# First attention: how far position scores run ahead of content scores, from four heads to five

## The chip, the cores and the metric

The kernel runs on one core of a Trainium2 chip. A core has five engines with an instruction queue each: TensorE (PE, products of matrices; PEld is its loading of weights), VectorE (DVE), ScalarE (ACT), GpSimd (POOL) and SyncE (SP), which here only issues DMA transfers. They wait for each other by semaphores. The metric is the device time of one execution in microseconds, lower is better; a time given is the median of several runs.

## What is computed

Eight sequences of 512 tokens and 128 features pass through four layers: attention with relative positions (16 heads of 8 features), a layer of eight experts with a small attention before it, causal attention (16 heads of 64), and one routed expert. The change lies in the first:

```python
content = jnp.einsum('bihd,bjhd->bhij', q + u_bias, k)
pos = jnp.einsum('bihd,jhd->bhij', q + v_bias, p)
pos = _relative_shift(pos)
attn = jax.nn.softmax((content + pos) * scale, axis=-1)
head = jnp.einsum('bhij,bjhd->bihd', attn, v).reshape(B, S, Dm)
return head @ Wo + bo
```

`_relative_shift` pads the 512x512 position scores of a head with a column of zeros and reads them again with another row length.

## The kernel before

One loop of eight turns (`nc.Fori(0, B)`) handles a sequence each; all engines meet at its end. The last layer (`routed_...`, L329 to L412) of one sequence is woven into the start of the next one's first attention.

**A head in the first attention.** `a_position` on TensorE (L983) computes the position scores of head h for one block of 128 tokens, four blocks to a head, into PSUM banks 2 and 3. Blocks 0 and 2 are copied out by VectorE (L726), blocks 1 and 3 by ScalarE (L553), into one of two buffers `posb` (in the trace `s_c`). SyncE writes the buffer to `scratch` in HBM (L423, 1026 KB) and reads it back shifted (L431, 1024 KB) into one of four slots (`ta`, `vl`, and two in `s_m_w`). Content scores come from `a_content` (L992, banks 0 and 1). VectorE adds them to the slot's rows and takes the minimum (`a_least`, L736), GpSimd negates and subtracts (`a_less`, L477), TensorE transposes (`a_turned`, L1001), ScalarE takes exponentials (`a_exp`, L560). After each group of four heads `a_values` (L1013) multiplies by v, and `a_by_token` (L1025) turns the result.

**Rows of the array.** `quadrant(h)` is partitions 32(h mod 4) to 32(h mod 4)+31. Both products of head h read their operands there, so h mod 4 also names the group of 32 rows of TensorE's array that they use. The stacks of a group of four heads are made by L973 (TensorE), L545 and L542 (ScalarE), L469 and L471 (GpSimd), L718 and L715 (VectorE).

**The order.** TensorE, ScalarE and VectorE each have a loop of steps, numbered s, from -LEAD on. TensorE's is

```python
for s_ in range(-LEAD, AH_ + 2):
    for u in range(2):
        for i in (2 * u, 2 * u + 1):
            if 0 <= s_ < AH_:
                a_content(s_, i)
            if s_ + LEAD < AH_:
                a_position(s_ + LEAD, i)
        for i in (2 * u, 2 * u + 1):
            if 0 <= s_ - 1 < AH_:
                a_turned(s_ - 1, i)
```

so step s computes content of head s, positions of head s+LEAD and transposes of head s-1. With LEAD = 4 the first two use the same row group. Group sums stand in steps 5, 9, 13 and 17.

**The waits around it.** The copy of head h's positions waits for the write of head h-2 (two buffers). SyncE's order is W(0), W(1), R(0), W(2), R(1), W(3), ... with W(h) the write and R(h) the read of head h; R(h) waits for W(h) to have landed and, from head 4 on, for the transposes of head h-4, which free its slot. The first steps carry work of the routed layer at places counted from -LEAD: two products L386 in each of the first two, L396 in the third. The products, copies and stacks for groups 1 to 3 stand at fixed steps (-3, -1, 1 on TensorE and ScalarE; -3, 0, 2 on VectorE).

Of the kernel before, what the change touches and what calls it, by code (L numbers as in the profile page):

```python
# [24 lines left out]
HG = AH_ // G  # L25
RING = 5
SLOTS = 4
LEAD = 4
UNIT = NB
A_SCALE = ADH ** -0.5  # L30

# [42 lines left out]
def build(nc, ins, out):  # L74
    ctx = ExitStack()
    with ctx:
# [276 lines left out]
        def routed_copy(act):  # L353
            act.wait_ge(sem["d_xt_pe"], n())
            act.activation(ot[:], bank(0), ACT.Copy).then_inc(sem["d_xt_act"], 1)  # L355
# [15 lines left out]
        def routed_exp(act):  # L371
            act.wait_ge(sem["r_dve"], n(1))
            act.activation(gate[:, 1, :, :], gate[:, 1, :, :], ACT.Exp).then_inc(sem["r_exp_act"], 1)
# [38 lines left out]
        with nc.Fori(0, B) as b:  # L412
            with nc.Block(no_gpsimd_drain=True) as block:
# [111 lines left out]
                def _(act):  # L525
# [9 lines left out]
                    def a_evacuate(g, w):  # L535

                        act.wait_ge(sem["a_q_pe"], n(2 * g + w))
                        if g:
                            act.wait_ge(sem["a_stack_dve"], n(2 * g - 2 + w))
                        source = bank((5 if w else 6) if g == 0 else 7)  # L540
                        if w:
                            act.activation(q32[:, 2, :], source, ACT.Identity, bias=k["a_bk"][:, g:g + 1]).then_inc(sem["a_q_act"], 1)  # L542
                        else:
                            for i, bias in enumerate((bqu, bqv)):
                                act.activation(q32[:, i, :], source, ACT.Identity, bias=bias[:, g:g + 1], scale=-A_SCALE  # L545
                                               ).then_inc(sem["a_q_act"], 1)

                    def a_position(h, i):

                        act.wait_ge(sem["a_pos_pe"], n(UNIT * h + i))  # L550
                        if h >= 2:
                            act.wait_ge(sem["a_write%d" % (h % 2)], 16 * (h // 2))
                        act.activation(posb[:, h % 2, i, 1:S + 1], bank(2 + i % 2), ACT.Copy).then_inc(sem["a_pos_act"], 1)  # L553

                    def a_exp(h, i):

                        act.wait_ge(sem["a_t_pe"], n(UNIT * h + i))
                        if h >= RING and i == 0:
                            act.wait_ge(sem["a_pv_pe"], n((h - RING) // HG))
                        act.activation(pt[:, h % RING, :, blk(i)], bank(4 + i % 2).rearrange("p (j c) -> p j c", j=NB), ACT.Exp  # L560
                                       ).then_inc(sem["a_exp_act"], 1)
# [9 lines left out]
                    routed_copy(act)  # L571
                    for s_ in range(-LEAD, AH_ + 1):
                        for u in range(2):
                            if 0 <= s_ - 1 < AH_:
                                a_exp(s_ - 1, 2 * u)
                            if s_ + LEAD < AH_:
                                a_position(s_ + LEAD, 2 * u + 1)
                            if 0 <= s_ - 1 < AH_:
# [3 lines left out]
                            if s_ in (-3, -1, 1):  # L582
                                a_evacuate((s_ + 5) // 2, u)
                        if s_ == -LEAD:
                            routed_exp(act)
                        if s_ == -LEAD + 1:
                            for c in range(NF):
# [99 lines left out]
                def _(dve):  # L687
# [23 lines left out]
                    def a_stacks(g, w):  # L711

                        dve.wait_ge(sem["a_hi_pool"], n(2 * g + w))
                        if w:
                            dve.scalar_tensor_tensor(out=st[:, g, 2, :], in0=qhi[:, 2, :], scalar=k["sel_k"][:],  # L715
                                                     in1=q32[:, 2, :], op0=ALU.mult, op1=ALU.add).then_inc(sem["a_stack_dve"], 1)
                        else:
                            dve.scalar_tensor_tensor(out=st[:, g, 0:2, :], in0=qhi[:, 0:2, :], scalar=k["sel_q"][:],  # L718
                                                     in1=q32[:, 0:2, :], op0=ALU.mult, op1=ALU.add).then_inc(sem["a_stack_dve"], 1)
# [29 lines left out]
                    a_stacks(0, 1)  # L749
                    for s_ in range(-LEAD, AH_):  # L750
                        for u in range(2):
# [650 lines left out]
```

## Time and profile before

| | us |
|---|---|
| median of 3 runs | 3307.76 |
| lowest of them | 3306.73 |
| the profiled execution | 3308.49 |
| its span, first to last instruction | 3306.7 |
| TensorE busy | 2869.9 (87%) |
| VectorE busy | 1697.0 (51%) |
| ScalarE busy | 1551.1 (47%) |
| GpSimd busy | 1188.6 (36%) |
| mean granted TensorE clock | 0.840 of 2.4 GHz |

Busy time is a union over the span; a product's end is modelled, so the distance from one start to the next tells more than a single duration. All rows in the section below are of the second sequence where they name times: its first attention runs from 455 us to some 620 us. "x2" in a timeline joins rows of one kind; the first starts at the time given, the last ends with the duration. A product of fp32 data appears as two records.

### The profile page before, as it was taken

To read this page: it belongs to the slowest core of one execution; us is meant where nothing else is said; L and a number is where in the kernel's file an instruction comes from. 1 tells how busy PE (TensorE), PEld (TensorE's weight loads), DVE (VectorE), ACT (ScalarE), POOL (GpSimd) and SP (SyncE) were. 2 spreads that over 40 slices of the span, in tenths; PEclk is the share of its full clock that TensorE was granted. 3 is DMA by queue.
4 is the path that set the end of the run, shared out by engine and by line. 5 is a ranking of instruction groups with operands and counts; after the bars stand their busy time and mean duration, and the time that the engine had idled before them with its cause. 6 is when DMAs were issued, how large, how long until landed. Compare 5 with 4: busy or idle time off the path is not lost. (4 is left out here: it accounts for less than half of the span.)

```text
span 3306.7 us, 53481 instructions
## 1 busy us (share of the span) xinstructions
PE 2869.9 (87%) x19680; PEld 1615.1 (49%) x19680; DVE 1697.0 (51%) x4622; ACT 1551.1 (47%) x3088; POOL 1188.6 (36%) x1322
## 2 busy tenths in 40 slices
PE   4888979889898897988979889798988889988898
PEld 1445544455444554455534555345553455544555
DVE  3545645366353664536544366443654447454474
ACT  3436544455344554455434545345444355343554
POOL 2324524244232442324423244332433325333253
PEclk8689986899677997689866999779997799767998
DMA  6950039400393005920059200790008800088000
GB/s 230 260 173 1 2 76 263 133 1 1 79 267 126 1 1 126 264 83 1 1 137 257 79 1 2 181 265 26 1 5 218 250 1 1 5 228 240 1 1 4
DMA packets 154045, 330.50 MB, mean 100 GB/s; under 512 B 7448, under 2 KB 18336, under 8 KB 151200
## 3 DMA queue, kind: packets, MB, share of 16 engines
q1 hardware_dynamic: 153760, 326.74, 35.7%
q8 instruction: 174, 2.85, 0.4%
q14 instruction: 111, 0.91, 0.1%
HBM read 185.16 MB, written 141.56 MB: 99 GB/s over the span
## 5 line engine op out<-in xcount | busy, mean ns | idle before, releaser
L560 ACT ACTIVATE pt<-ps 128x512 f32<-128x512 f32 x512 | 300.3, 598 | 336.4 <-PE ps L1001 336.4
L658 ACT ACTIVATE pt<-ps 128x512 f16<-128x512 f32 (+3 forms) x512 | 223.8, 437 | 464.5 <-PE ps L1206 454.7
L885 DVE CUSTOM_DVE_ANT_0 xn<-ps,k_mask_s 128x128 bf16<-128x128 f32 (+3 forms) x512 | 243.8, 488 | 260.3 <-PE ps L1177 260.0
L983 PE MATMUL ps<-pstk,st 32*128 32x512 f16 x512 | 244.6, 497 | 118.5 <-DVE s_c L726 108.0
L1205 PE MATMUL ps<-pt 64*128 64x512 f16 (+3 forms) x1536 | 310.9, 312 | 0.0
L726 DVE COPY s_c<-ps 128x512 f32<-128x512 f32 x256 | 176.4, 689 | 237.6 <-DMA scratch<-s_c 192.5
L495 POOL TENSOR_TENSOR pt<-pt 128x512 f16<-128x512 f32 x128 | 148.3, 1159 | 410.8 <-ACT pt L631 410.8
L553 ACT ACTIVATE s_c<-ps 128x512 f32<-128x512 f32 x256 | 152.4, 595 | 212.7 <-PE ps L983 108.9
L992 PE MATMUL ps<-st 32*128 32x512 f16 x512 | 236.8, 482 | 12.6 <-DVE am L736 10.2
L477 POOL TENSOR_SCALAR s_m_w<-s_m_w,am 128x512 f32<-128x512 f32 x256 | 187.8, 740 | 159.4 <-DVE am L736 157.3
L502 POOL TENSOR_TENSOR pt<-ot,pt 128x512 f16<-128x512 f32 x128 | 148.2, 1158 | 258.4 <-ACT ot L661 258.4
L513 POOL TENSOR_TENSOR a<-ta 128x512 f32<-128x512 f32 x128 | 162.7, 1271 | 193.2 <-DVE ta L874 193.2
L1001 PE MATMUL ps<-k_ident,s_m_w 128*128 128x128 f32 x1024 | 208.4, 370 | 5.0 <-POOL s_m_w L477 2.7
L1001 PEld LDWEIGHTS ps<-k_ident,s_m_w 128*128 128x128 f32 x1024 | 164.7, 191 | 83.5 <-issue 39.3
L519 POOL TENSOR_TENSOR pt<-a,pt 128x512 f16<-128x512 f32 x128 | 147.9, 1156 | 132.1 <-ACT pt L645 131.2
L736 DVE CUSTOM_DVE_ANT_0 s_m_w<-ps,s_m_w 128x512 f32<-128x512 f32 x256 | 169.8, 684 | 37.1 <-PE ps L992 36.3
L1109 PE MATMUL ps<-s_m_w,pt 128*128 128x128 f16 x1024 | 174.8, 219 | 15.9 <-issue 11.9
L628 ACT ACTIVATE pt<-ps,k_m_b 128x512 f16<-128x512 f32 x256 | 176.9, 691 | 24.1 <-PE ps L1111 24.1
L874 DVE TENSOR_TENSOR ta<-ps,k_c_turn 128x512 f32<-128x512 f32 x256 | 174.6, 682 | 14.3 <-PE ps L1111 14.2
L837 DVE TENSOR_TENSOR pt<-pt 128x512 f16<-128x512 f32 x128 | 88.7, 693 | 175.5 <-ACT pt L631 175.5
L631 ACT ACTIVATE pt<-ps,k_m_b 128x512 f32<-128x512 f32 x256 | 177.9, 695 | 0.0
L477 POOL TENSOR_SCALAR vl<-vl,am 128x512 f32<-128x512 f32 x128 | 88.6, 696 | 242.9 <-DVE am L736 241.6
(221 smaller groups left out, 6933.0 us busy)
## 6 DMA issues: line engine op xcount, KB each, us to landing
scratch<-s_c SPq DMA_DIRECT2D x128, 1026.0 KB, 10.6
s_m_w<-scratch SPq DMA_DIRECT2D x64, 1024.0 KB, 10.3
ta<-scratch SPq DMA_DIRECT2D x32, 1024.0 KB, 10.3
vl<-scratch SPq DMA_DIRECT2D x32, 1024.0 KB, 10.8
s_c<-wc_kept SPq DMA_DIRECT2D x8, 2560.0 KB, 11.1
s_m_w<-w_kept SPq DMA_DIRECT2D x8, 2048.0 KB, 7.7
pt<-in_m_w SPq DMA_DIRECT2D x2, 2048.0 KB, 14.7
wc_kept<-s_c SPq DMA_DIRECT2D x1, 2560.0 KB, 10.8
```

The costliest lines, as they stand in the source:

```text
L477: pool.tensor_scalar(row, row, -1.0, am[:, h % 2, i:i + 1], ALU.mult, ALU.add).then_inc(sem["a_less_pool"], 1)
L560: act.activation(pt[:, h % RING, :, blk(i)], bank(4 + i % 2).rearrange("p (j c) -> p j c", j=NB), ACT.Exp).then_inc(sem["a_exp_act"], 1)
L628: act.activation(mh[:, w % 8, :], bank(UP[w % 4]), ACT.Relu, bias=bias).then_inc(sem["m_relu_act"], 1)
L631: act.activation(mr[:, w % 4, :], bank(UP[w % 4]), ACT.Relu, bias=bias).then_inc(sem["m_relu_act"], 1)
L658: act.activation(ph[:, 4 * (h % 2) + j, j * P:S], s, ACT.Exp, scale=C_SCALE).then_inc(sem["c_exp_act"], 1)
L726: dve.tensor_copy(posb[:, h % 2, i, 1:S + 1], bank(2 + i % 2)).then_inc(sem["a_pos_dve"], 1)
L885: dve.tensor_tensor_reduce(junk[:, u % 2, 0:w], bank((2, 5)[u % 2])[:, 0:w], k["mask_s"][:, (NB - 1 - i) * P:(NB - 1 - i) * P + w], 1.0, N ...
L983: pe.matmul(bank(2 + i % 2), st[q, g, 1, blk(i)], pstk[q, g, :], start=True, stop=True).then_inc(sem["a_pos_pe"], 1)
L992: pe.matmul(bank(i % 2), st[q, g, 0, blk(i)], st[q, g, 2, :], start=True, stop=True).then_inc(sem["a_s_pe"], 1)
L1001: last = pe.transpose(bank(4 + i % 2)[:, blk(j)], slots[h % SLOTS][:, i, blk(j)], ident[:])
L1109: pe.matmul(dst, a[0], b_[0], start=begin, stop=True, skip_group_check=True)
L1205: pe.matmul(s, a[rows, kk, blk(j)], b_[rows, q, j * P:S], start=False, stop=True, skip_group_check=True)
```

## The change

One number: LEAD becomes 5.

```diff
 RING = 5
 SLOTS = 4
-LEAD = 4
+LEAD = 5
 UNIT = NB
```

Step s now computes positions of head s+5 beside content of head s, so their row groups are (s+1) mod 4 and s mod 4. The loops begin at step -5. Positions run out after step 10. The copies in step s wait for the write of head s+3, where it was s+2. The routed layer's pieces begin one step earlier together with the loop; the work on groups 1 to 3 stays at its steps.

TensorE at the start of a sequence (L983 positions, L386 and L396 routed layer, L973 query and key of a group; in the unchanged row above, positions of head 0 have been computed):

```order
 L983 MATMUL ps<-pstk,st 128x512 x4
 L386 MATMUL ps<-ot,k_d_w 128x512 x2
+L983 MATMUL ps<-pstk,st 128x512 x4
+L386 MATMUL ps<-ot,k_d_w 128x512 x2
 L983 MATMUL ps<-pstk,st 128x512 x2
 L973 MATMUL ps<-xt,k_a_wq 128x512
 L983 MATMUL ps<-pstk,st 128x512 x2
 L973 MATMUL ps<-xt,k_a_wk 128x512
-L386 MATMUL ps<-ot,k_d_w 128x512 x2
-L983 MATMUL ps<-pstk,st 128x512 x4
 L396 MATMUL ps<-k_d_w,pt 128x128 x16
```

Head 1's four position products now stand together, and group 1's query and key moved from among them to head 2's.

VectorE at the same place (L726 copies of positions, L718 and L715 stacks of group 1, the others routed layer):

```order
-L726 COPY s_c<-ps 128x512
-L718 SCALAR_TENSOR_TENSOR st<-qhi,k_sel_q,q 128x1024
-L726 COPY s_c<-ps 128x512
-L715 SCALAR_TENSOR_TENSOR st<-qhi,k_sel_k,q 128x512
+L726 COPY s_c<-ps 128x512 x2
 L377 TENSOR_REDUCE gm<-gate 128x4
 L379 RECIPROCAL gm<-gm 128x4
 L381 TENSOR_TENSOR gm<-gate,gm 128x4
-L726 COPY s_c<-ps 128x512 x2
+L726 COPY s_c<-ps 128x512
+L718 SCALAR_TENSOR_TENSOR st<-qhi,k_sel_q,q 128x1024
+L726 COPY s_c<-ps 128x512
```

Both copies of head 1 now precede the stack L718, which stands between head 2's instead.

TensorE towards the end of the attention, in step 11 (L992 content, L1001 transposes):

```order
 L1001 MATMUL ps<-k_ident,vl 128x128 x8
-L992 MATMUL ps<-st 128x512
-L983 MATMUL ps<-pstk,st 128x512
-L992 MATMUL ps<-st 128x512
-L983 MATMUL ps<-pstk,st 128x512
+L992 MATMUL ps<-st 128x512 x2
 L1001 MATMUL ps<-k_ident,s_m_w 128x128 x8
```

Step 11 has lost its positions; those of the last head are in step 10 now.

## Rows read from the trace of the kernel before

**Rows 1.** The page: busy time, and the DMA share in 40 slices.
```profile
PE 2869.9 (87%) x19680; PEld 1615.1 (49%) x19680; DVE 1697.0 (51%) x4622; ACT 1551.1 (47%) x3088; POOL 1188.6 (36%) x1322
DMA  6950039400393005920059200790008800088000
```

**Rows 2.** Stretches of 4 us: busy per engine, granted clock, DMA share, GB/s.
```profile
472.00:476.00 4.00, 3.43 (x8) 1.18 (x8) 2.75 (x5) 3.24 (x6) 1.97 (x2) 1.00 0.00 0
...
528.00:532.00 4.00, 4.00 (x16) 2.27 (x14) 0.70 (x2) 1.86 (x4) 0.95 (x2) 0.50 0.99 287
...
536.00:540.00 4.00, 4.00 (x31) 1.98 (x24) 2.40 (x8) 2.00 (x4) 1.32 (x2) 1.00 0.70 239
...
572.00:576.00 4.00, 4.00 (x26) 2.16 (x24) 3.76 (x12) 3.08 (x6) 2.28 (x5) 1.00 0.64 210
```

**Rows 3.** Groups by line: busy us, mean ns of one, idle before, releaser.
```profile
L726 DVE COPY s_c<-ps 128x512 f32<-128x512 f32 x256 | 176.4, 689 | 237.6 <-DMA scratch<-s_c 192.5 <-PE ps L983 45.1
...
L1013 PE MATMUL ps<-pt,va 128*32 128x512 f32 x1024 | 145.9, 721 | 5.5 <-ACT pt L560 5.5
```

**Rows 4.** Timeline of SyncE: start, duration, transfer; writes are L423, reads L431.
```profile
465.77 9.71 SPq L423 DMA_DIRECT2D scratch<-s_c  x2
475.54 0.50 SPq L431 DMA_DIRECT2D ta<-scratch  x1
479.35 0.36 SPq L423 DMA_DIRECT2D scratch<-s_c  x1
...
516.91 0.36 SPq L431 DMA_DIRECT2D vl<-scratch  x1
521.61 0.36 SPq L423 DMA_DIRECT2D scratch<-s_c  x1
...
532.47 0.36 SPq L431 DMA_DIRECT2D s_m_w<-scratch  x1
539.76 0.36 SPq L423 DMA_DIRECT2D scratch<-s_c  x1
540.21 0.46 SPq L431 DMA_DIRECT2D ta<-scratch  x1
...
548.07 0.36 SPq L431 DMA_DIRECT2D vl<-scratch  x1
...
581.69 0.36 SPq L431 DMA_DIRECT2D vl<-scratch  x1
...
589.37 8.27 SPq L431 DMA_DIRECT2D s_m_w<-scratch  x2
```

**Rows 5.** Timeline of TensorE in a half of step 4.
```profile
525.32 0.63 PE L983 MATMUL ps<-pstk,st 32*128 32x512 f16 x1
525.74 0.63 PE L992 MATMUL ps<-st 32*128 32x512 f16 x1
526.17 0.63 PE L983 MATMUL ps<-pstk,st 32*128 32x512 f16 x1
526.73 1.97 PE L1001 MATMUL ps<-k_ident,s_m_w 128*128 128x128 f32 x8
528.63 0.60 PE L992 MATMUL ps<-st 32*128 32x512 f16 x1
```

**Rows 6.** Timeline at head 1's position scores, TensorE and VectorE.
```profile
470.70 0.60 PE L983 MATMUL ps<-pstk,st 32*128 32x512 f16 x2
...
473.21 1.28 DVE L718 SCALAR_TENSOR_TENSOR st<-qhi,k_sel_q,q 128x1024 f16<-128x1024 f16 x1 [3.19 <-POOL qhi L469]
474.42 0.68 DVE L726 COPY s_c<-ps 128x512 f32<-128x512 f32 x1
```

**Rows 7.** Timeline of TensorE at the end: starts of steps 12 and 13, group sum, steps 14 and 15.
```profile
585.98 1.03 PE L992 MATMUL ps<-st 32*128 32x512 f16 x2
...
591.70 1.03 PE L992 MATMUL ps<-st 32*128 32x512 f16 x2
...
594.55 4.29 PE L1013 MATMUL ps<-pt,va 128*32 128x512 f32 x32
...
600.77 0.60 PE L992 MATMUL ps<-st 32*128 32x512 f16 x2
...
604.07 0.60 PE L992 MATMUL ps<-st 32*128 32x512 f16 x2
```

## The prediction

> **What bounds the kernel now.** The eight sequences cost about 410 us each, so I read one of them, the second, whose first attention begins near 455 us. The page's busy line [rows 1] says TensorE 87%, and stops there: it is an average over stages. The DMA line under it shows what is special about this stage. In each sequence there are one or two slices at 9 and then slices at 0: all DMA traffic of the kernel sits in the first attention. Next come the stretches of 4 us [rows 2]. Between 528 and 532 us TensorE is busy 4.00 of 4.00 us at a granted clock of 0.50 (1.2 GHz), and the DMA engines are busy too, at 0.99. So two resources are full at once, and a saving on one of them is worth only what the other has idle. The DMA share falls in three places: 0.00 at 472 to 476, 0.70 at 536 to 540, 0.64 at 572 to 576.
>
> The groups by line [rows 3] say who is waiting: VectorE's copies of position scores (L726) stood 192.5 us for writes to scratch. SyncE's timeline [rows 4] gives the pace. R(k), the read of head k, is issued when W(k), its write, has landed, wherever SyncE waits for nothing else; so the time of an R row is the landing of its write. W(5) landed at 516.91 and W(13) at 581.69: 64.8 us for 8 heads, **8.1 us per head**. TensorE's own rows at 1.2 GHz [rows 5]: products start 0.43 us apart (525.32, 525.74, 526.17), eight transposes take 1.90 us (526.73 to 528.63), so a head with positions is 8 x 0.43 + 3.8 = 7.2 us. TensorE is just under the DMA pace.
>
> **The change part by part.**
>
> *The products.* Per head there are four content and four position products, alternating. Before, both use the same 32 partitions; after, neighbouring ones. No row here shows two products in different row groups. What comes nearest is L1013 [rows 3]: 1024 products of 721 ns (738 us) in 145.9 us of busy time, since four of them use different columns. So a pair lies between 0.43 us (side by side) and 0.86 us (as now); I take side by side. There are 11 heads in which both kinds run: 11 x 4 x 0.43 = 18.9 us per sequence on TensorE. How much is on the path? Behind it stands the DMA at 0.99. I cost it at nothing in the middle, because the gate of each step is a landing, not a product.
>
> The Trainium skill (TensorE: Matmul & The Clock Gate, "The mechanism" under Part 3) says that tiles in different row groups overlap almost completely, with 4 ns between their starts. By that rule the pair costs 0.43 us, as I took it; were those 18.9 us all on the path, it would be 151 us over eight sequences. That is a rival below, priced from the same rows.
>
> *The waits move by one head.* This is the other side of LEAD. The copy of position scores of head h needs W(h-2) landed. Step s copied head s+4, so its gate was W(s+2); now it is head s+5 and W(s+3). Behind that copy stand, on VectorE the second minimum, on ScalarE the exponentials, on TensorE the second half of the transposes. SyncE issues R(s+3) only after all transposes of head s-1, and they are in step s. So R(k) is no longer issued at the landing of W(k) but about 4 us behind it, right ahead of W(k+2). Size of that lag: W(7) was issued at 521.61, 4.7 us after W(5) landed at 516.91 [rows 4]. Transfers in flight at that moment are R(k-1) and W(k+1), issued one period earlier, that is 8.1 - 4.7 = 3.4 us before, and together worth almost a period; so the engines just stay fed. Check with a pair issued on a nearly empty queue: W(9) at 539.76 and R(8) at 540.21; W(9) landed at 548.07, 8.3 us later. As second of the two it would need some 2 us more. Loop: 4.7 + 8.3 + 2 = 15 us for two heads, 7.5 per head, still under 8.1. So **the middle keeps its pace: 0**, with bounds of 0.3 us per head to either side, 8 x 0.3 = 2.4 us per sequence.
>
> *The start.* Before, head 1's second copy on VectorE waited 3.19 us plus 1.2 us for stacking group 1 [rows 6], and W(1) was issued at 475.11 (the second of the two in the first row of [rows 4], 465.77 + 9.71 - 0.37). Now the copies of head 1 stand alone; TensorE's product at 470.70 is ready for them, two copies of 0.69 us later W(1) goes, near 471.8. The DMA hole at 472 to 476 is filled: **-3.3 us**. The stacking now delays W(2) instead: copy, 2 scaled copies, cast and stack again, about 480 against 479.35; but W(2) was queued behind R(0) and W(1) anyway and lands earlier with them. Routed products and the store of the last output stay where they are. One head more (head 4) is computed before the first content product. It waits for W(2), which would land near 490, close to the 488 at which content began; the content side is ahead of its reads there, so nothing.
>
> *The group sums.* L1013 for group g runs in step 5 and 9 in the first half, for some 4.7 us. It delays what follows in that step: W(9) left 7.3 us after W(7)'s landing (532.47 to 539.76 [rows 4]) in place of 4.7. Before, steps 5 and 9 delayed W(9) and W(13). Now they delay R(8), W(10) and R(12), W(14). The second hole thus falls behind W(13), and W(13) comes some **3 us** sooner (7.3 - 4.7 = 2.6, and what the queue loses by starting again), but TensorE is that much late in step 10: **+2 us**.
>
> *The end.* This is the price. The last positions (head 15) were in step 11, gated by W(13); now they are in step 10, with the same gate. So one more step of content and transposes lies behind the gate of W(13). In [rows 7] step 12 starts at 585.98 and step 13 at 591.70: 5.7 us per step, TensorE gapless at 1.2 GHz. Then group sum, and step 14 at 600.77. R(15) was issued at 597.27 (second of the row at 589.37) and was needed at 604 or so: little slack now, 4 to 5 us after. So the tail gets **+5.7 us**, or 3.3 us if it were at 2.4 GHz (600.77 to 604.07).
>
> *Sum* per sequence: -3.3 - 3 + 2 + 5.7 = **+1.4 us**, eight times: +11 us. Against the profiled execution's 3308.5 us (span 3306.7; the median of the runs is 3307.8) that is 3319; I say **3318 us**.
>
> **Bounds.** Start: 0 to -4 (the hole). Middle: -2.4 to +2.4. Second hole: -3 to 0. Tail with step 10: +3.3 to +7.7. The lowest sum is -6.1, the highest +10.1 us: 3259 to 3389. They will hardly all meet on one side.
>
> **Rivals.**
> 1. *TensorE was the real pace in the middle* (faster). For it: 4.00 of 4.00 busy. Then overlapping products would bring up to 18.9 us per sequence, 151 us, 3157. Against it: the DMA share of 0.99 in the same stretch. What is really free is the idle DMA time: 4 us at the start, 0.30 and 0.36 of 4 us twice and as much again around them, together 7 to 8 us, and that gives 8 x 7.5 = 60 us, **3248 us**. Chance 0.08.
> 2. *The loop becomes the bound* (slower). R(k) and W(k+2) leave together, after the queue has run low. If the lag is 6 us rather than 4.7 and the pair takes 11.5 rather than 10.3, a head takes 8.75 us, 0.65 more than now, over ten heads 6.5 us, with the 1.4 us of the sum 8 us per sequence: **3372 us**. It decides from lag plus landing of 16.2 us on. For it: the margin is 1 us per head. Chance 0.15.
> 3. *The tail warms up or hides* : with TensorE gapless for two steps at 2.4 GHz the tail costs 3.3, not 5.7; sum -1, **3300 us**. Against it: it was gapless at 0.50 in 528 to 532. Chance 0.17.
> 4. *The products don't overlap.* Then steps are as long as now, 0.4 us more lag per head, and the sum moves by +1 to +2 us: **3330 us**. No sign for it but the absence of a row. Chance 0.1.
> The forecast itself has 0.5.
>
> **How the numbers follow.** Cases 3, 4 and the forecast are all within 2% (66 us, 8.3 us per sequence; about what a measurement of this kernel tells from no change). Of rival 1, a third passes -66 us if the middle gains beyond the holes (0.04); of rival 2 rather less than half passes +66 us (0.07). So faster 0.04, same 0.89, slower 0.07. The likeliest case alone has 3295 to 3345; the range for 8 in 10 reaches toward both rivals: 3275 to 3365.
>
> **What would show it.** Right: L983 and L992 in pairs with nearly the same start; W(1) issued 3 us earlier; R rows 4 us behind landings, each just ahead of a W; 8.0 to 8.2 us per head in the middle; step 14 some 25 us, not 19, behind W(13)'s landing. Wrong: a pace under 7.8 us (rival 1) or over 8.5 with gaps in the DMA share in every head (rival 2); a granted clock of 1.00 in steps 11 and 12 (rival 3); starts 0.43 us apart (rival 4).

## The result and the profile after

The changed kernel takes 3395.6 us (median of 4 runs, 3387.5 to 3398.9) against 3307.2 us before: ratio 1.027, 95% interval 1.024 to 1.030. It is **slower by 88 us**, some 11 us per sequence; the forecast was 3318 us with a range from 3275 to 3365. Of the four executions of the kernel before, one took 7675.8 us and is left out of the ratio; the others took 3299.2 to 3307.8 us.

The page of the changed kernel, busy time and DMA share, and its DMA issues (the last number is the median from issue to landing):

```profile
PE 2844.3 (84%) x19680; PEld 1623.8 (48%) x19680; DVE 1696.7 (50%) x4622; ACT 1556.7 (46%) x3088; POOL 1185.4 (35%) x1322
DMA  7950049300592006910079000780007800088000
...
scratch<-s_c SPq DMA_DIRECT2D x128, 1026.0 KB, 12.7
s_m_w<-scratch SPq DMA_DIRECT2D x64, 1024.0 KB, 8.2
```

No engine's busy time rose by more than 9 us against [rows 1], and TensorE's fell by 26. The same 128 writes take longer: 12.7 us from issue to landing, where the page of before has

```profile
scratch<-s_c SPq DMA_DIRECT2D x128, 1026.0 KB, 10.6
```

The groups by line of the changed kernel, to be held against [rows 3], and behind them the row of L983 before:

```profile
L983 PE MATMUL ps<-pstk,st 32*128 32x512 f16 x512 | 240.7, 527 | 227.1 <-DVE s_c L726 223.9 <-DVE st L718 3.1
...
L726 DVE COPY s_c<-ps 128x512 f32<-128x512 f32 x256 | 176.6, 690 | 384.1 <-DMA scratch<-s_c 313.7 <-PE ps L983 70.3
```
```profile
L983 PE MATMUL ps<-pstk,st 32*128 32x512 f16 x512 | 244.6, 497 | 118.5 <-DVE s_c L726 108.0 <-ACT s_c L553 7.2 <-DVE st L718 3.0
```

The copies' wait for writes rose from 192.5 to 313.7 us, 15 us per sequence, and TensorE's wait for those copies from 108.0 to 223.9 us.

Where the time came from is read best between landings. The trace gives each write's; the table has means over sequences 2 to 8, in us, "end" being the start of VectorE's sum L771 after the output projection.

| stretch | before | after | difference |
|---|---|---|---|
| first write issued, to W(1) landed | 19.6 | 14.9 | -4.7 |
| first write issued, to W(5) landed | 51.1 | 48.5 | -2.6 |
| W(5) landed to W(13) landed ("the middle") | 64.1 | 70.8 | +6.7 |
| W(13) landed to end | 38.1 | 44.0 | +5.9 |
| whole attention | 164.8 | 174.8 | +10.0 |

The last three stretches and what precedes the first write (11.5 us in both kernels) make up the whole; the remaining 1 us per sequence lies outside the attention.

**The middle.** SyncE's timeline of the changed kernel, second sequence, to be held against [rows 4]:

```profile
521.57 0.36 SPq L431 DMA_DIRECT2D vl<-scratch  x1
522.02 0.46 SPq L423 DMA_DIRECT2D scratch<-s_c  x1
530.10 0.36 SPq L431 DMA_DIRECT2D s_m_w<-scratch  x1
530.55 0.46 SPq L423 DMA_DIRECT2D scratch<-s_c  x1
538.77 0.36 SPq L431 DMA_DIRECT2D s_m_w<-scratch  x1
539.23 0.46 SPq L423 DMA_DIRECT2D scratch<-s_c  x1
```

These are R(5) and W(7), R(6) and W(8), R(7) and W(9): always in pairs, the read ahead, over 8 us apart. W(8), issued at 530.55, is what VectorE and ScalarE wait for next. Stretches of 4 us of the changed kernel, as in [rows 2], and its whole middle:

```profile
521.00:525.00 4.00, 4.00 (x16) 1.99 (x14) 2.22 (x6) 1.84 (x4) 2.35 (x3) 0.50 0.78 146
525.00:529.00 4.00, 2.13 (x9) 1.15 (x9) 2.84 (x7) 1.09 (x2) 1.36 (x2) 0.50 1.03 352
529.00:533.00 4.00, 3.82 (x18) 2.28 (x16) 0.98 (x4) 2.17 (x4) 1.38 (x2) 0.63 0.74 137
533.00:537.00 4.00, 1.41 (x5) 0.48 (x6) 2.17 (x6) 1.08 (x2) 0.77 (x2) 0.80 0.98 313
...
517.00:588.00 71.00, 52.83 (x264) 28.40 (x264) 33.21 (x86) 27.25 (x50) 23.45 (x32) 0.68 0.92 241
```

The DMA share falls to 0.78 and 0.74 and comes back to 1.03 and 0.98 within each head. TensorE is busy 52.83 of 71 us, idle for 18, where before it was idle for under 6 of 64 (shown under rot4); so its granted clock, 0.68 on average against 0.70, is not what lengthens the stretch. The timeline of the changed kernel, all engines, around the end of step 4 and in step 5:

```profile
538.63 0.60 PE L992 MATMUL ps<-st 32*128 32x512 f16 x1
538.63 0.60 PE L983 MATMUL ps<-pstk,st 32*128 32x512 f16 x1
...
539.03 0.63 PE L992 MATMUL ps<-st 32*128 32x512 f16 x1
539.03 0.63 PE L983 MATMUL ps<-pstk,st 32*128 32x512 f16 x1
...
542.90 0.69 DVE L726 COPY s_c<-ps 128x512 f32<-128x512 f32 x1 [2.93 <-DMA scratch<-s_c]
...
545.39 0.38 PE L992 MATMUL ps<-st 32*128 32x512 f16 x1
545.39 0.39 PE L983 MATMUL ps<-pstk,st 32*128 32x512 f16 x1
```

Two things are to be seen. Content and position products now start at the same time to 0.01 us, and two pairs are 0.40 us apart: the overlap is real. And the copy at 542.90 has waited for W(8), which landed at 542.81 by the trace, 12.3 us after its issue.

**The end**, TensorE's timeline of the changed kernel against [rows 7]:

```profile
592.17 1.03 PE L992 MATMUL ps<-st 32*128 32x512 f16 x2
...
597.89 1.03 PE L992 MATMUL ps<-st 32*128 32x512 f16 x2
...
603.61 1.03 PE L992 MATMUL ps<-st 32*128 32x512 f16 x2
...
606.47 5.60 PE L1013 MATMUL ps<-pt,va 128*32 128x512 f32 x32
...
614.00 0.60 PE L992 MATMUL ps<-st 32*128 32x512 f16 x2
```

Steps 11, 12 and 13 start 5.72 us apart, and step 14 starts 25.7 us after W(13)'s landing (588.3 by the trace); before it was 600.77 - 581.69 = 19.1. The means over sequences 2 to 8 are 25.3 and 19.6: 5.7 us, one step.

### The profile page after: what moved, and what is told of

Read it like the earlier page. It is cut to its first block and busy times, and to the rows that moved or that the text cites. A ratio compares the mean times of both kernels' runs of the same rounds, so it can differ in the third digit from the quotient of the medians.

```text
span 3393.0 us, 53481 instructions
## 1 busy us (share of the span) xinstructions
PE 2844.3 (84%) x19680; PEld 1623.8 (48%) x19680; DVE 1696.7 (50%) x4622; ACT 1556.7 (46%) x3088; POOL 1185.4 (35%) x1322
## 5 line engine op out<-in xcount | busy, mean ns | idle before, releaser
L983 PE MATMUL ps<-pstk,st 32*128 32x512 f16 x512 | 240.7, 527 | 227.1 <-DVE s_c L726 223.9
L726 DVE COPY s_c<-ps 128x512 f32<-128x512 f32 x256 | 176.6, 690 | 384.1 <-DMA scratch<-s_c 313.7
L992 PE MATMUL ps<-st 32*128 32x512 f16 x512 | 236.2, 515 | 18.8 <-DVE am L736 18.0
L1001 PE MATMUL ps<-k_ident,s_m_w 128*128 128x128 f32 x1024 | 219.8, 385 | 5.0 <-POOL s_m_w L477 2.7
L1001 PEld LDWEIGHTS ps<-k_ident,s_m_w 128*128 128x128 f32 x1024 | 174.6, 200 | 69.4 <-issue 51.3
L983 PEld LDWEIGHTS ps<-pstk,st 32*128 32x128 f16 x512 | 42.7, 97 | 335.4 <-DVE s_c L726 272.5
L736 DVE CUSTOM_DVE_ANT_0 s_m_w<-ps,s_m_w 128x512 f32<-128x512 f32 x256 | 169.3, 685 | 45.4 <-PE ps L992 44.8
L1109 PE MATMUL ps<-s_m_w,pt 128*128 128x128 f16 x1024 | 174.8, 219 | 15.8 <-issue 11.8
## 6 DMA issues: line engine op xcount, KB each, us to landing
scratch<-s_c SPq DMA_DIRECT2D x128, 1026.0 KB, 12.7
```

Source lines behind the costliest of these rows:

```text
L726: dve.tensor_copy(posb[:, h % 2, i, 1:S + 1], bank(2 + i % 2)).then_inc(sem["a_pos_dve"], 1)
L983: pe.matmul(bank(2 + i % 2), st[q, g, 1, blk(i)], pstk[q, g, :], start=True, stop=True).then_inc(sem["a_pos_pe"], 1)
L992: pe.matmul(bank(i % 2), st[q, g, 0, blk(i)], st[q, g, 2, :], start=True, stop=True).then_inc(sem["a_s_pe"], 1)
L1001: last = pe.transpose(bank(4 + i % 2)[:, blk(j)], slots[h % SLOTS][:, i, blk(j)], ident[:])
L1109: pe.matmul(dst, a[0], b_[0], start=begin, stop=True, skip_group_check=True)
```

## Experiments

The theory drawn from these rows, **A**: in LEAD 5 the read R(k) leaves late and right ahead of W(k+2), so that each write stands behind a read; the loop from the landing of W(k) by lag, queue and transfer to that of W(k+2) then sets the pace. It fits the rows: a lag of 4.5 us (W(5) landed at 517.5 by the trace, W(7) issued at 522.02) and the page's median landing of 12.7 us make 17.2 us for two heads; with the means of the middle itself, 4.43 and 13.27 us, it is 17.7, and four such loops are its 70.8 us. Rivals: **B**, the later gate costs by itself, whatever the queue; **C**, the overlapping products cost. Later came **T**: the products set the pace where the loop is loose.

All ratios are to the kernel before, run on the same chip; its own median there was 3287.4 us for hold4 to rot4, 3297.0 us for samewf5, same5, wfirst4 and rotstart4, and 3298.6 us for the other three, so times from different chips are compared by ratio. "Middle" is from landing to landing, mean over sequences 2 to 8. "Lag + landing" splits it: from the landing of W(k) to the issue of W(k+2), and from there to its landing, mean over the four loops from W(5) to W(13) of each sequence; four times their sum is the middle.

| kernel | LEAD | same row group | what differs | ratio (95%) | middle, us | lag + landing, us | W(13) to end |
|---|---|---|---|---|---|---|---|
| before | 4 | yes | | 1 | 64.1 | 6.35 + 9.67 | 38.1 |
| after | 5 | no | | 1.027 (1.024 to 1.030) | 70.8 | 4.43 + 13.27 | 44.0 |
| hold4 | 4 | yes | reads held | 1.021 (1.017 to 1.025) | 72.5 | 6.07 + 12.05 | 41.0 |
| wfirst5 | 5 | no | write ahead of read | 0.980 (0.976 to 0.984) | 55.9 | 4.19 + 9.78 | 43.1 |
| early5 | 5 | no | transposes first | 0.989 (0.985 to 0.992) | 56.7 | 3.07 + 11.11 | 41.4 |
| rot4 | 4 | no | layout | 0.986 (0.983 to 0.990) | 57.9 | 5.21 + 9.27 | 37.9 |
| samewf5 | 5 | 9 of 11 | write ahead of read | 1.000 (0.997 to 1.003) | 61.2 | 5.14 + 10.16 | 42.9 |
| same5 | 5 | 9 of 11 | layout | 1.024 (1.018 to 1.030) | 70.7 | 4.94 + 12.75 | 44.1 |
| wfirst4 | 4 | yes | write ahead of read | 1.020 (1.013 to 1.027) | 70.1 | 9.39 + 8.15 | 43.5 |
| early4 | 4 | yes | transposes first | 0.998 (0.995 to 1.001) | 61.4 | 5.32 + 10.02 | 37.2 |
| rotstart4 | 4 | no | layout, early start | 0.981 (0.975 to 0.988) | 57.9 | 4.79 + 9.69 | 37.7 |
| earlywf5 | 5 | no | both orders | 0.988 (0.984 to 0.993) | 57.0 | 3.05 + 11.21 | 41.5 |
| earlyrotstart4 | 4 | no | layout, early start, transposes first | 0.978 (0.974 to 0.982) | 57.5 | 3.83 + 10.55 | 36.8 |

### hold4: the held read alone

```diff
 if h >= SLOTS:
-    sp.wait_ge(sem["a_t_pe"], n(UNIT * (h - SLOTS) + UNIT - 1))
+    sp.wait_ge(sem["a_t_pe"], n(UNIT * (h - SLOTS + 1) + UNIT - 1))
```

> LEAD stays 4 and one wait is made stricter: the read of head k waits for the transposes of head k-3 instead of k-4, so it leaves about 4 us behind the landing of W(k), ahead of W(k+2), as in the changed kernel; row groups, copies' gates, start and end stay as before. Theory A (the held read, which puts itself between the landing of W(k) and W(k+2) in the loop): the middle, landing of W(5) to landing of W(13), goes from 64 us to about 71 us per sequence, the end stays as long as before, and the time is 3307 + 8 x 7 = 3363 us (3345 to 3380). Theory B (what costs is that the copies wait for a later write, or the overlapping products): no part of that is here, so 3307 us within 10.

Measured 3360.6 us, 73 above the kernel before on that chip, ratio 1.021; the middle went from 64.1 to 72.5 us. SyncE's timeline of hold4 has the same pairs as the changed kernel:

```profile
526.02 0.36 SPq L431 DMA_DIRECT2D vl<-scratch  x1
526.48 0.46 SPq L423 DMA_DIRECT2D scratch<-s_c  x1
533.68 0.36 SPq L431 DMA_DIRECT2D s_m_w<-scratch  x1
534.14 0.46 SPq L423 DMA_DIRECT2D scratch<-s_c  x1
```

With LEAD 4, old row groups and the copies' old gates the loss in the middle is there in full, and all of it is in the landing (12.05 us in place of 9.67). B and C are not needed for it. The end grew by 2.9 us too, which A did not have: R(15) lands 25.2 us after W(13), against 21.8 before (means over sequences 2 to 8), and the last minimum starts 0.12 us behind it, waiting for it. And W(5) lands 47.8 us after the first write is issued, against 51.1.

### wfirst5: the write ahead of the read

```diff
 a_write(2)
-a_read(1)
 ...
 for h in range(3, AH_):
     a_write(h)
-    a_read(h - 1)
+    a_read(h - 2)
+a_read(AH_ - 2)
 a_read(AH_ - 1)
```

> LEAD 5, and SyncE's order becomes W(k+2) ahead of R(k) instead of behind it. Theory A: R(k) no longer stands between the landing of W(k) and that of W(k+2); issue to landing of a write falls from 12.7 us to 9 or 10, the middle from 71 us back to 64 to 65, and what is left of the loss is end plus start, 5.8 - 3.1 = 2.7 us per sequence: 3396 - 8 x 7 = 3340 us (3325 to 3355). Theory B (the later gate costs by its lag, whatever is in the queue): the middle stays at 70 to 71 us, 3385 to 3400 us.

Measured 3226.3 us, ratio 0.980: the direction of A, but well under what A gave, 3340 us or a ratio of 1.010. The middle fell to 55.9 us, not to 64. The copies' gate is still the later one and the reads still leave some 5 us behind a landing; they only stand behind the write now (W(6) landed at 509.73, R(6) left at 514.72):

```profile
514.27 0.36 SPq L423 DMA_DIRECT2D scratch<-s_c  x1
514.72 0.46 SPq L431 DMA_DIRECT2D s_m_w<-scratch  x1
521.08 0.36 SPq L423 DMA_DIRECT2D scratch<-s_c  x1
521.53 0.46 SPq L431 DMA_DIRECT2D s_m_w<-scratch  x1
```

On the page of wfirst5 a write takes 9.3 us to land and a read into the slots of `s_m_w` 12.3, so the wait has changed sides:

```profile
scratch<-s_c SPq DMA_DIRECT2D x128, 1026.0 KB, 9.3
s_m_w<-scratch SPq DMA_DIRECT2D x64, 1024.0 KB, 12.3
```

B falls. What A did not have is why the pace is now 7.0 us per head and not the 8.0 of before: the landing is that of before again (9.78 us), but the lag is 4.19 us, not 6.35.

### early5: the read released early

On TensorE `a_turned` goes ahead of the products of its half step (and on ScalarE both exponentials ahead of the copy):

```diff
+for i in (2 * u, 2 * u + 1):
+    if 0 <= s_ - 1 < AH_:
+        a_turned(s_ - 1, i)
 for i in (2 * u, 2 * u + 1):
     if 0 <= s_ < AH_:
         a_content(s_, i)
     if s_ + LEAD < AH_:
         a_position(s_ + LEAD, i)
-for i in (2 * u, 2 * u + 1):
-    if 0 <= s_ - 1 < AH_:
-        a_turned(s_ - 1, i)
```

> LEAD 5, but in each half step TensorE transposes head s-1 ahead of the content and position products, and ScalarE takes both exponentials ahead of its copy, so R(s+3) is released without waiting for W(s+3) behind those. Theory A: reads leave at the landing of their write again, the middle is 63 to 65 us, 3335 us (3320 to 3355). Theory B (any LEAD 5 loop is slow since the write of head s+3 gates the step): 3385 to 3400 us.

Measured 3250.6 us, ratio 0.989, middle 56.7 us. A second, independent way of taking the read out from between landing and write gives much the same, a little slower, and again a middle shorter than before.

### rot4: neighbouring row groups without moving a wait

```diff
 def quadrant(h):
-    return slice(32 * (h % HG), 32 * (h % HG) + 32)
+    q = (h % HG + h // HG) % HG
+    return slice(32 * q, 32 * q + 32)
 ...
 t[:, :, 0:3, :] = w.reshape(w.shape[0], AH_, 1, ADH)
+t = t[:, [HG * g + (q - g) % HG for g in range(G) for q in range(HG)]]
```

> LEAD stays 4; instead the head at place i of group g is laid on partitions 32((i+g) mod 4), by permuting the weights' columns on the host, so that content of head s and positions of head s+4 use neighbouring row groups with no wait moved. Theory A (transfers set the pace, the overlap is harmless and frees TensorE of 0.43 us per pair at 1.2 GHz): starts of the pairs coincide, the middle stays at 62 to 65 us, 3307 us, at best 3270. Theory C (the overlap itself is what costs, for instance by a lower granted clock): the time goes towards 3396 us with the row groups alone.

Measured 3245.7 us, ratio 0.986, at A's best (3270 of 3307, or 0.989) or a little under it; C falls. TensorE's timeline of rot4 (its lines are one higher):

```profile
520.17 0.60 PE L993 MATMUL ps<-st 32*128 32x512 f16 x1
520.18 0.60 PE L984 MATMUL ps<-pstk,st 32*128 32x512 f16 x1
520.58 0.63 PE L993 MATMUL ps<-st 32*128 32x512 f16 x1
```

So 0.40 us per pair, where [rows 5] have 0.85, brought 6.2 us per sequence in the middle. The products had been on the path, although the DMA engines were busy nearly all the time: they stand in the lag, between the landing of W(k) and the copy that W(k+2) waits for, and the lag fell from 6.35 to 5.21 us. The stretch from W(5) to W(13), before and in rot4, one after the other:

```profile
517.00:581.00 64.00, 58.30 (x266) 28.00 (x265) 31.52 (x84) 26.91 (x50) 22.16 (x32) 0.70 0.95 255
```
```profile
509.00:567.00 58.00, 52.37 (x266) 27.10 (x265) 31.35 (x84) 27.05 (x50) 22.03 (x32) 0.71 0.99 290
```

The DMA share went from 0.95 to 0.99, but the bytes per second rose by 14%. TensorE's busy time went down by as much as the stretch, from 58.30 of 64 us to 52.37 of 58.

### samewf5 and same5: the overlap taken out of LEAD 5

Both lay head i of group g on partitions 32((i-g) mod 4), which puts content of head s and positions of head s+5 back into one row group in 9 of 11 steps; samewf5 has wfirst5's order besides.

```diff
-    q = (h % HG + h // HG) % HG
+    q = (h % HG - h // HG) % HG
 ...
-t = t[:, [HG * g + (q - g) % HG for g in range(G) for q in range(HG)]]
+t = t[:, [HG * g + (q + g) % HG for g in range(G) for q in range(HG)]]
```

(against rot4's lines.)

> As wfirst5 (LEAD 5, W(k+2) ahead of R(k)), but the heads of group g are laid on partitions 32((i-g) mod 4), so that in 9 of the 11 steps with both kinds content of head s and positions of head s+5 use the same row group again. Theory T (once the loop is loose, TensorE's products set the pace in the middle, and the overlap is what took it from 8.0 to 7.0 us per head): pairs start 0.43 us apart again, the middle goes from 56 back to 63 or 64 us, the ratio to the kernel before is 1.000 to 1.015. Theory Q (the order of the queue brought the gain, the overlap nothing): middle 56 us, ratio 0.98 as before.

Measured 3296.8 us, ratio 1.000. In its TensorE timeline the starts are 0.40 to 0.43 us apart again:

```profile
529.33 0.60 PE L993 MATMUL ps<-st 32*128 32x512 f16 x1
529.73 0.63 PE L984 MATMUL ps<-pstk,st 32*128 32x512 f16 x1
```

The ratio is at the low end of T's. The middle, 61.2 us, is 5.3 above wfirst5's, if not the 63 or 64 that T gave. So in the loose loop the overlap is worth 2.0% of the kernel at LEAD 5 (1.000 against 0.980), and 1.4% at LEAD 4 (1 against rot4's 0.986).

> The changed kernel with its read still held, but row groups equal again in 9 of 11 steps. Theory A (the loop of landing, lag and next landing sets the pace, TensorE is hidden in it): only the product that stands in the lag counts, 0.43 us per loop of two heads, so the middle goes from 71 to 72 or 73 us, ratio 1.030 to 1.036. Theory T alone (every product counts): 11 x 4 x 0.43 = 18.9 us per sequence more at worst, some 6 us as in rot4, ratio 1.04 to 1.05.

Measured 3365.0 us, ratio 1.024, against 1.027 of the changed kernel: intervals that overlap, and middles of 70.7 and 70.8 us. In the held loop the overlap is worth nothing that can be measured. Both theories had forecast more than was measured (A 1.030 to 1.036): the lag did grow by 0.51 us, close to A's 0.43, but the landing shrank by 0.52. Why it gives back just that is open. The four kernels wfirst5, samewf5, after and same5 make a square: taking the overlap out lengthens the middle by 5.3 us per sequence where the loop is loose, by nothing where reads are held.

### wfirst4: the same order at LEAD 4

The edit of wfirst5 in the kernel before.

> The kernel before with only SyncE's order changed: W(k+2) ahead of R(k); LEAD 4, same row groups. Theory T: TensorE sets the pace at 7.4 us per head plus the group sums, so nothing moves: ratio 0.995 to 1.005, middle 63 to 65 us. Theory Q: the order of the queue is worth something by itself, middle 57 to 60 us, ratio 0.985 or less.

Neither: ratio 1.020, slower, middle 70.1 us. The groups by line of wfirst4 show the wait for writes nearly gone:

```profile
L726 DVE COPY s_c<-ps 128x512 f32<-128x512 f32 x256 | 176.0, 688 | 60.6 <-PE ps L983 44.2 <-DMA scratch<-s_c 16.3
```

Instead VectorE idles before the minimum L736, which needs the read of its own head. The trace's view of line L736 puts 357 us of this down to "issue", that is, to nothing that it shows:

```profile
  issue: 357.1, 72
  PE ps L992: 119.6, 61
```

Before, issue was 3.1 us there. The landings name what it is:

```profile
573.76 0.69 DVE L736 CUSTOM_DVE_ANT_0 vl<-ps,vl 128x512 f32<-128x512 f32 x1 [4.16 <-issue]
```

This is the first minimum of head 9, and R(9) landed at 573.64, 0.12 us earlier; so it is, within 0.5 us, in 65 of the 70 heads 4 to 13 of sequences 2 to 8. Before, a read had landed 2.8 us ahead on average. At LEAD 4, R(k) behind W(k+2) leaves only at the end of step k-2, and its head is due in step k. At LEAD 5, W(k+2) leaves a step earlier. That fifth head is what gives the reads the room; the order is good only with it (samewf5, with the same order at LEAD 5 and nearly the same row groups, is at 1.000).

### rotstart4, early4, earlywf5 and earlyrotstart4: can the parts be added

rotstart4 is rot4 with group 1's products, copies and stacks at step -2:

```diff
-if s_ in (-3, -1, 1):
+if s_ in (-2, -1, 1):
     a_qk((s_ + 5) // 2, u)
```

> rot4 (LEAD 4, neighbouring row groups by layout) and the one thing that LEAD 5 did well at the start: the products, copies and stacks of group 1 stand one step later, at step -2, so head 1's positions are copied without them. W(1) leaves 4 us sooner. If the start is worth at LEAD 4 what it was at LEAD 5 (W(5) landed 3 us sooner) the ratio falls from rot4's 0.986 to 0.979; if W(2) and what waits for group 1's stacks gives it back, it stays at 0.986.

Ratio 0.981, near the first case, but its interval (0.975 to 0.988) touches rot4's. W(1) landed at 14.6 us after the first issue instead of 19.0, W(5) at 47.4 instead of 48.5: most of the 4 us was given back by W(5).

> The kernel before (LEAD 4, same row groups) with the order of early5 alone. The reads were never held there, so if the order matters only by releasing them, nothing moves: middle 63 to 65 us, ratio 0.995 to 1.005. If the order also shortens the lag between a landing and the next write (the copy no longer behind exponentials that wait for transposes), the middle falls by 1 to 3 us, ratio 0.99 to 0.995.

Ratio 0.998, interval 0.995 to 1.001, so nothing that can be told from before, with a middle 2.7 us shorter: the lag is 1.0 us per loop shorter and the landing 0.35 us longer.

> LEAD 5 with both remedies, the writes ahead of the reads and the transposes ahead of the products. Each alone brought the middle to 56 or 57 us. If transfers are the limit behind both, the two together give no more than the better one: middle 55 to 56 us, ratio 0.978 to 0.985. If each removes a wait of its own, middle under 54 us and ratio under 0.975.

Ratio 0.988, middle 57.0 us: the two remedies do not add. It came out above wfirst5's 0.980 and above both forecasts; why is open.

> rotstart4 (LEAD 4, neighbouring row groups by layout, group 1's stacks one step later) with the order of early5: transposes of head s-1 ahead of the products of the step, both exponentials ahead of ScalarE's copy. It has the loose loop, the overlap, the early start and the short end of LEAD 4. If the parts add, the middle is 55 to 57 us as in wfirst5 and early5, W(5) lands at 46 to 47 us and the end stays at 37 to 38 us: some 3 us per sequence under rotstart4, ratio 0.970 to 0.978. If LEAD 4 leaves the reads too little time, 0.981 as rotstart4.

Measured 3216.8 us, **ratio 0.978** (0.974 to 0.982): the lowest of all, with the short end of LEAD 4 (36.8 us) and 47.2 us to W(5), but a middle of 57.5, not 55 to 57. What the early start and the end had given was kept; the order of early5 added nothing to the middle that rotstart4 (57.9) did not have. It is told apart neither from wfirst5 (0.980) nor from rotstart4 (0.981).

## Why the prediction was wrong

**The pace of the middle: wrong, and it decides.** The step that failed is the check of the loop, and in it the landing of a write behind its read. W(9), issued just ahead of R(8), landed in 8.3 us, and "As second of the two it would need some 2 us more": 10.3 us, with the lag 15 us for two heads, so "the middle keeps its pace: 0". Measured in the middle, the lag is 4.4 us, as forecast, but the landing takes 13.3, and the loop 17.7. This term was 3 us too small in each of four loops. W(9) of the kernel before had a nearly empty queue ahead of it. W(9) of the changed kernel, issued at 539.23, has the whole of R(7) ahead of it (issued at 538.77) and W(8) still on its way (landed at 542.81); it landed at 552.35, 13.1 us after its issue. The forecast gave the middle 2.4 us per sequence at most to either side; +6.7 was measured. The mechanism was rival 2, priced at 3372 us and given 0.15: its sign, over 8.5 us per head with the DMA share falling in every head, is in the rows above (8.8 us), and hold4 shows it alone.

**The DMA share as a ceiling: wrong.** "a saving on one of them is worth only what the other has idle", argued from 0.99, was the reason to cost 18.9 us of TensorE at nothing. rot4 saved 6.2 us in the middle with the share hardly changed. The comparison of 7.2 us per head on TensorE with 8.1 between landings had also left out the group sums, 4.3 to 4.7 us each and two of them in those eight heads; TensorE was busy 58.30 of the 64 us. In the changed kernel this error stayed hidden, since there the held loop set the pace (same5). Rival 1's 3157 us was too much also for the loose loop: its 18.9 us are 11 heads, 13.8 for the eight of the middle, and 6.2 of them came through.

**The group sums: right for the lag, wrong for the time.** The two long lags of before, W(7) to W(9) and W(11) to W(13), fell from 8.1 and 7.9 us to 4.5 each (means over sequences 2 to 8), as the moved sums should bring; but the longer landings took more than that, and no 3 us came out of it. Nor is there the +2 us in step 10: step 11 starts 3.9 us after W(13) has landed, where step 12 started 4.3 us after it.

**The start: right for W(1), not shown further on.** -3.3 us were forecast; W(1) landed 4.7 us sooner, W(5) 2.6. How much of the 2.6 the early start made is open: in hold4, whose start is that of before, W(5) came 3.3 us sooner as well, and rotstart4, which changes only the start of rot4, kept 1.1 of 4.4 us.

**The end: the extra step right, the rest not.** +5.7 us for the extra step: steps are 5.72 us apart, and step 14 stands 25.3 us behind the landing where it was 19.6. With the +2 us above the forecast had +7.7 from W(13) on, of which 5.9 were measured. wfirst5, whose middle is mended, still has 43.1 us there against 38.1.

**The overlap: right as a fact.** Pairs start together, which was taken without a row. The Trainium skill (TensorE: Matmul & The Clock Gate, "The mechanism" under Part 3) says that products in different row groups overlap, 4 ns from start to start. The trace agrees: both start at 538.63, and over the whole run of the changed kernel the median distance from a content product to the position product nearest to it is 4 ns (299 pairs less than 1 us apart), where it was 399 ns before. The signs of rivals 3 and 4 did not appear.

What the change could have brought: at the pace of the loose loop the overlap 5 to 6 us per sequence and the start up to 3; the held loop took the first away and 7 us more, and the longer end took 6.

## What to carry to other kernels

Before running a stage further ahead, write down the loop that each buffer closes: landing, what is queued behind its wait, issue, everything ahead in the DMA queue, landing. A transfer that others wait for must not stand behind one that nobody needs yet; here exchanging the two turned +2.7% into -2.0%, and the same exchange at a lead of four cost 2.0%, since the reads then had no room. And a layout can give two products different row groups without moving any wait.

## What the runs showed of the hardware

In this stage the busy share of the DMA engines did not tell how near their limit they were. The middle ran at 255 GB/s with a share of 0.95, at 290 GB/s with 0.99 (rot4), and in wfirst5 at 302 GB/s with 1.01:

```profile
504.00:560.00 56.00, 50.25 (x264) 27.17 (x264) 33.85 (x88) 27.33 (x52) 23.48 (x32) 0.70 1.01 302
```

Products on neighbouring groups of 32 rows, each of 512 columns, started within 0.01 us of each other and a pair took 0.40 us at a granted clock of 0.50, no longer than one product alone (0.43 in [rows 5]). TensorE stayed at that clock in steps 11 and 12 of the changed kernel, although gapless:

```profile
592.00:598.00 6.00, 6.00 (x23) 3.50 (x22) 2.62 (x8) 2.79 (x7) 3.01 (x5) 0.50 0.83 186
598.00:604.00 6.00, 6.00 (x21) 3.40 (x21) 2.62 (x8) 2.67 (x5) 2.72 (x4) 0.50 1.09 211
```

A write of 1026 KB took 9.67 us on average to land in the middle of the kernel before, 12.05 and 13.27 right behind a read (hold4, the changed kernel) and 9.78 right ahead of one (wfirst5).
